# Output stores on two semaphores with four buffers, and two small VectorE operations less per tile, in the last stage of a four-layer kernel

**Trace summary.** How to read it: one execution, slowest core, us unless ns; L and a number is a source line. 1 busy time by engine, 2 the same in 40 slices (tenths; PEclk the granted TensorE clock), 3 DMA queues, 4 the chain that set the end, 5 groups by cost and what they waited for, 6 DMA issues and landing times.

```text
span 1706.6 us, 48158 instructions
## 1 busy us (share of the span) xinstructions
PE 1548.4 (91%) x15349; PEld 1480.0 (87%) x15350; DVE 1217.4 (71%) x2689; ACT 977.6 (57%) x1891; POOL 911.8 (53%) x824
## 2 busy tenths in 40 slices
PE   4889989988994799999999999999999999688996
PEld 2889989988893799999999999999999998587895
DVE  5567767767775487878787878787878787378765
ACT  3456456455652456565666666666666666356664
POOL 5455555555554556565656565656565653055433
PEclk9999999999996799999999999999999999899998
DMA  8321221222113424343434343434344340034322
GB/s 239 118 86 52 93 87 50 94 92 93 44 49 87 89 51 92 64 90 65 88 67 87 67 87 68 85 69 84 71 82 73 80 76 17 26 103 112 93 63 66
DMA packets 239607, 136.43 MB, mean 80 GB/s; under 512 B 156223, under 2 KB 228185, under 8 KB 239065
## 3 DMA queue, kind: packets, MB, share of 16 engines
q1 hardware_dynamic: 225689, 125.44, 32.2%
q10 hardware_dynamic: 13888, 10.62, 2.4%
HBM read 107.16 MB, written 28.84 MB: 80 GB/s over the span
## 4 chain that ended last, share of the span: by engine, by line
PE 71%; DVE 9%; issue 6%; ACT 4%; POOL 3%; ACTq 2%; SPq 2%; DMA 2%; DVEq 1%; POOLq 0%
PE ps L356 20%; PE ps L358 18%; PE ps L357 18%; PE ps L766 5%; PE ps L627 4%; DVE ht_h L1567 3%; PE ps L740 2%; PE ps L754 2%; DVE ht_l L1340 1%; DVE stats L1353 1%; ACT ps L1180 1%; PE ps L820 1%; POOL rstd L1933 1%; ACTq L1191 1%; PE ps L813 1%
## 5 line engine op out<-in xcount | busy, mean ns | idle before, releaser
L1340 DVE TENSOR_TENSOR hid_l<-hid,hid_h 128x512 fp32r<-128x512 f32 x264 | 186.9, 711 | 149.4 <-ACT hid_h L1109 81.2
L356 PE MATMUL ps<-xh,wc_hi 128*128 128x256 f32 x720 | 214.3, 298 | 28.0 <-DVE xl L1340 16.2
L357 PE MATMUL ps<-xl,wc_hi 128*128 128x256 f32 x720 | 207.2, 288 | 0.0
L358 PE MATMUL ps<-xh,wc_lo 128*128 128x256 f32 x720 | 207.2, 288 | 0.0
L1737 POOL TENSOR_TENSOR rstd<-vare,minus_half 128x2 f32<-128x2 f32 x99 | 82.3, 831 | 233.3 <-DVE vare L1362 233.3
L1023 ACT ACTIVATE hid<-ps,cols 128x256 f32<-128x256 f32 x272 | 114.1, 471 | 155.4 <-PE ps L358 155.4
L356 PE MATMUL ps<-wc_hi,hid_h 128*128 128x256 f32 (+1 forms) x680 | 199.3, 293 | 2.1 <-DVE hid_l L1340 2.1
L357 PE MATMUL ps<-wc_lo,hid_h 128*128 128x256 f32 (+1 forms) x680 | 196.0, 288 | 0.0
L358 PE MATMUL ps<-wc_hi,hid_l 128*128 128x256 f32 (+1 forms) x680 | 195.6, 288 | 0.0
L1883 POOL TENSOR_TENSOR stage<-stage,amax 128x1024 f32<-128x1024 f32 x64 | 122.1, 1908 | 115.4 <-DVE amax L1529 115.4
L356 PEld LDWEIGHTS ps<-xh,wc_hi 128*128 128x128 f32 x720 | 140.9, 196 | 43.0 <-DVE xl L1340 21.1
(11 more groups left out here) (276 smaller groups left out, 5104.7 us busy)
## 6 DMA issues: line engine op xcount, KB each, us to landing
stage<-fside_Bx16xSxS SPq DMA_DIRECT2D x124, 256.0 KB, 5.1
ada<-emb_dram SPq DMA_DIRECT2D x124, 128.0 KB, 2.9
xin<-x SPq DMA_DIRECT2D x144, 64.0 KB, 2.1
l_out<-yout SPq DMA_DIRECT2D x35, 256.0 KB, 2.3
out<-stage SPq DMA_DIRECT2D x140, 64.0 KB, 2.0
shared<-l_out ACTq DMA_DIRECT2D x34, 256.0 KB, 2.8
stage<-L_cond_Wi SPq DMA_DIRECT2D x8, 1024.0 KB, 5.0
stage<-L_cond_Wo SPq DMA_DIRECT2D x8, 1024.0 KB, 7.5
```

The lines of the kernel that those rows point to most:

```text
L356: pe.matmul(o, lhs[0], rhs[0], start=first, stop=False)
L357: pe.matmul(o, lhs[0], rhs[1], start=False, stop=False)
L358: return pe.matmul(o, lhs[1], rhs[0], start=False, stop=last)
L1340: return dve.tensor_tensor(out_t, whole, high.bitcast(F32), ALU.subtract)
```

**Starting point.**

- time, median of 3 runs: 1704.74 us (1702.23 to 1705.16)
- the profiled execution: 1708.45 us, span 1706.6 us
- granted TensorE clock, mean of the span: 0.962
- busy over the span: TensorE 91%, VectorE 71%, ScalarE 57%, GpSimd 53%
- TensorE, VectorE busy in 1520 to 1560 us (short tiles): 34.48, 34.48 of 40 us
- TensorE, VectorE busy in 1640 to 1680 us (long tiles): 39.45, 25.78 of 40 us
- from one GpSimd root to the next, first class (1518.19, 1522.57): 4.38 us
- the same, second class (1576.54, 1581.12): 4.58 us
- output store DMAs (four to a tile): 140, median 2.0 us from issue to landing

**Task.**

```python
out_nr  = gelu(x @ w1_nr  + b1_nr)  @ w2_nr  + b2_nr
out_tsr = gelu(x @ w1_tsr + b1_tsr) @ w2_tsr + b2_tsr
out_sr  = gelu(gelu(x @ w1_sr + b1_sr) @ w2_sr + b2_sr) @ w3_sr + b3_sr
out = where(c == 0, out_nr, where(c == 1, out_tsr, where(c == 2, out_sr, 0)))
y = x + out
mu = mean(y, -1);  var = mean((y - mu) ** 2, -1)
return (y - mu) * rsqrt(var + 1e-5) * gamma + beta
```

**Patch.** The y ring has four buffers instead of two. Stores of even and odd tiles count on two semaphores; SyncE's loop takes two stores a turn, and tells GpSimd that a buffer is free through a semaphore of its own. An odd number of stores is filled up with an empty one, to rows behind the output's. The negative mean, which this stage does not use, is no longer computed in it, and epsilon is added by GpSimd ahead of its root, with a wait on its own result.

```diff
-ROWS = B + QS
+ROWS = B + 2 * QS
...
-        y_ring = stage[:, :, 0:PAIRS * D]
+        y_ring = stage[:, 0, :].rearrange("p (b n) -> p b n", b=4)
...
-            def c_store(j):
+            def c_store(j, sem_out):
...
-                sp.wait_ge(s["c_out"], apart(sp, j * (16 * QS) + 3 * (16 * QS)))
                 sp.wait_ge(s["c_y"], j + 3)
                 sp.wait_ge(s["const_in"], 16)
-                store_quad(dst, ring(y_ring, (j + 1) % 2), out, s["c_out"])
+                store_quad(dst, ring(y_ring, (j + 1) % 4), out, sem_out)
...
-            with sp.Fori(0, n_c) as j:
-                c_store(j)
-            c_store(n_c)
+            n_two = sp.snap((n_c + 2) // 2)
+            with sp.Fori(0, n_two) as t:
...
+                c_store(t * 2, s["c_out_even"])
+                sp.wait_ge(s["c_out_odd"], apart(sp, t * (16 * QS) + 16 * QS))
+                sp.sem_inc(s["c_free"], 1)
+                c_store(t * 2 + 1, s["c_out_odd"])
+                sp.wait_ge(s["c_out_even"], apart(sp, t * (16 * QS) + 16 * QS))
+                sp.sem_inc(s["c_free"], 1)
             sp.wait_ge(s["c_x_in"], apart(sp, (n_c + LEAD) * 16))
-            sp.wait_ge(s["c_out"], apart(sp, (n_c + 4) * (16 * QS)))
+            sp.wait_ge(s["c_out_odd"], apart(sp, n_two * (16 * QS) + 16 * QS))
...
-                layer_stats(res, s["c_stat"], 2 * g + 4, s["c_var"], 1e-5)
+                for p in range(PAIRS):
+                    last = dve.bn_stats(stats[:, p, :], res[:, p, :])
+                last.then_inc(s["c_stat"], 1)
+                dve.wait_ge(s["c_stat"], apart(dve, g + 2))
+                for p in range(PAIRS):
+                    last = dve.bn_aggr(mv[:, p, :], stats[:, p, :])
+                last.then_inc(s["c_var"], 1)
                 dve.wait_ge(s["c_scaled"], g + 2)
+                dve.wait_ge(s["c_var"], g + 2)
...
                 pool.wait_ge(s["c_var"], apart(pool, g + 2))
+                pool.tensor_scalar(vare[:, :], mv[:, :, 1], 1e-5, None, ALU.add).then_inc(s["c_vare"], 1)
+                pool.wait_ge(s["c_vare"], apart(pool, g + 2))
                 pool.tensor_tensor(rstd[:, :], vare[:, :], minus_half[:, :], ALU.pow).then_inc(s["c_rstd"], 1)
...
-                pool.wait_ge(s["c_out"], apart(pool, (g + 3) * (16 * QS)))
-                pool.tensor_tensor(ring(y_ring, (g + 2) % 2), yscaled[:, :, :], row("L3_cond_beta"), ALU.add)\
+                pool.wait_ge(s["c_free"], apart(pool, g + 3))
+                pool.tensor_tensor(ring(y_ring, (g + 2) % 4), yscaled[:, :, :], row("L3_cond_beta"), ALU.add)\
                     .then_inc(s["c_y"], 1)
...
-            pool.sem_inc(s["c_out"], 3 * (16 * QS))
+            pool.sem_inc(s["c_free"], 4)
+            pool.sem_inc(s["c_out_odd"], 16 * QS)
...
             c_offset(g1 - 1)
+            pool.wait_ge(s["c_y"], apart(pool, g1 + 3))
+            pool.sem_inc(s["c_y"], 1)
```

More of the change, by code:

```diff
@@ L109, in constants @@
     put("slot", np.arange(A_SLOTS))
-    put("slot4", np.arange(A_SLOTS) % QS)
+    put("slot4", np.arange(A_SLOTS) % (2 * QS))
     put("quads", [-1.0] + [QS * j for j in range(1, NQ)])
@@ L175, in build @@
         dst_i = sb("dst_i", [1, 1, QS + C_SLOTS], I32)
-        dst_bytes = sb("dst_bytes", [1, C_TILES + 1, QS], U8)
+        dst_bytes = sb("dst_bytes", [1, C_TILES + 2, QS], U8)
         slot_i = sb("slot_i", [1, 2, B], I32)
@@ L334, in build @@
             c_x_in c_x c_xT c_xh c_xl c_fc1 c_fc1b c_gelu c_hi1 c_split1 c_mid c_wide c_hi c_split c_out_ps c_res c_stat c_var
-            c_rstd c_centred c_scaled c_y c_blank c_out_rows c_out gs_chain setup_ps""".split()
+            c_rstd c_centred c_scaled c_y c_blank c_out_rows c_out_even c_out_odd c_free c_vare gs_chain setup_ps""".split()
         sems = {}
@@ L582, in _ @@
             n_c = total(sp, 1)
-            with sp.Fori(0, n_c) as j:
-                c_store(j)
-            c_store(n_c)
+            n_two = sp.snap((n_c + 2) // 2)
+            with sp.Fori(0, n_two) as t:
+                t = nc.s_assert_within(t, 0, (C_TILES + 2) // 2 - 1,
+                                       skip_runtime_bounds_check_because="t is below half the number of stores")
+                c_store(t * 2, s["c_out_even"])
[4 more added lines that the diff above has]
+                sp.sem_inc(s["c_free"], 1)
             sp.wait_ge(s["c_x_in"], apart(sp, (n_c + LEAD) * 16))
-            sp.wait_ge(s["c_out"], apart(sp, (n_c + 4) * (16 * QS)))
+            sp.wait_ge(s["c_out_odd"], apart(sp, n_two * (16 * QS) + 16 * QS))
         @block.tensor
@@ L1298, in _ @@
                     then(dve.tensor_tensor(sempty, sempty, k("slot4")[0:1, :], ALU.mult))
-                    then(dve.tensor_scalar(dst_i[:, 0, 0:QS], k("slot")[0:1, 0:QS], float(B), None, ALU.add))
+                    then(dve.tensor_scalar(dst_i[:, 0, 0:QS], k("slot")[0:1, 0:QS], float(B + QS), None, ALU.add))
                     then(dve.scalar_tensor_tensor(dst_i[:, 0, QS:], srow[:, 0:C_SLOTS], float(B),
                                                   sempty[:, 0:C_SLOTS], ALU.add, ALU.add))
-                    rows_of = dst_i[:, 0, 0:(C_TILES + 1) * QS].rearrange("p (g q) -> p g q", q=QS)
+                    rows_of = dst_i[:, 0, 0:(C_TILES + 2) * QS].rearrange("p (g q) -> p g q", q=QS)
                     then(dve.tensor_copy(dst_bytes[:, :, :], rows_of))
```

**After the run.** The kernel needs nearly the same time, 0.5% more.

The changed kernel takes 1712.13 us (median of 5 runs, 1710.95 to 1715.33) against 1704.74 us: a ratio of 1.005, 95% interval 1.0037 to 1.0064, so it is slower by 6 to 11 us. The profiled execution took 1714.49 us, its span is 1712.7 us, the mean granted clock 0.963 (0.962 before). VectorE's busy time falls from 1217.4 to 1211.5 us, GpSimd's rises from 911.8 to 928.8 us, and the output store DMAs go from 140 to 144.

What follows compares the result with a forecast made beforehand. Short tiles were taken as bound by a loop across engines, long tiles by TensorE, the second class by stores. 2.3 + 0 + 1.6, about 4 us more, gave 1708.4 us, between 1703.5 and 1712.0.

Steps and rivals of the forecast that it cites:

- the loop statistics, root, scaling, copies, statistics: Short tiles: no single engine is full; this loop sets the period, 4.38 us a tile in the first class.
- The size of that step: Short tiles, aggregation's end to root's start: 0.65 us, 0.2 more per tile, 2.3 us over the first class's 11 tiles.
- the second class gains nothing: Second class of short tiles: GpSimd's 1.70 us store wait ends, but the lengthened loop also takes 4.58 us.
- long tiles, held by TensorE, would not move: Long tiles: TensorE is busy for 39.45 of 40 us, so the change moves nothing there.
- The end: Kernel's end: 35 stores become 36, the last one empty; the end moves by 1.4 us, 1.6 with loads of addresses.
- The way to the other side: Short tiles: GpSimd's operation and wait overlap, loop 0.1 us shorter, kernel 1702 us; faster by over 0.2% had chance 0.13.

**Why the prediction was right in its direction and wrong in its size.**

The main cause of the measured loss is the move of the variance to GpSimd: it closes the loop of each short tile later, 4.72 us instead of 4.38 in the first class and 4.58 in the second. With the variance put back on VectorE, and the rest of the change kept, the tiles were 4.38 us apart in both classes and the last stage 7.05 us shorter. The second cause is the empty store at the end: without it the last stage was 4.4 us shorter. The new stores by themselves gain: with the variance back on VectorE and no empty store the kernel took 0.9981 of the time before (0.9966 to 0.9997).

- That short tiles are held by the loop statistics, root, scaling, copies, statistics, and that two VectorE operations off it do not pay for one GpSimd operation on it: right. VectorE's two operations are gone from the stretch between the end of the statistics and the start of the root, yet it went from 0.44 us to 0.82.
- The size of that step failed. The prediction took an operation of 0.25 us, from another one of the same shape, and 0.23 us of own wait: 0.65 us in all, 0.2 more than before. The operation took 0.48 us, the step from VectorE 0.19 and the own wait 0.15; with 0.04 us off the root, that is 0.35 more per tile. From the first root to the twelfth, over 11 tiles, it came to 3.6 us, not 2.3. The traces point to the reason: the operation that the price was taken from (0.29 us, 26 us into the kernel) ran where VectorE did nothing, whereas the new one runs beside VectorE's multiplication by gamma and ended 0.08 to 0.10 us after the first half of it all 35 times. The Trainium skill ("GPSIMD Engine Reference", section 3.1, Elementwise — side-by-side cycle accounting) puts a dispatch in software, with two hops, in front of each GpSimd instruction and one in front of VectorE's. The trace does not show that this makes up the 0.48 us: a multiplication of the same shape took 0.19 us on GpSimd where VectorE was out of its way.
- That the second class gains nothing, since its wait for stores (1.70 us) goes as the loop grows: the mechanism was right, and its price followed from the same mis-sized step. It loses 0.14 us a tile, 1.0 us over the class. The gain hidden under it showed with the variance back on VectorE: 4.38 instead of 4.58 us.
- That long tiles, held by TensorE, would not move: right. Their roots stay 8.2 us apart in every kernel.
- The end failed as a sum. The prediction had 2.6 us for the empty store, 0.2 for loads of addresses, for which it gave no row, and 1.2 us back from the wait for the store before: 1.6 us. The runs showed 3.9: from the last y to the end it was 5.75 us before, 9.63 with the change, and 5.41 with the change but without the empty store. So that store cost 4.2 us, most of it 2.64 for its issues and 1.49 ahead of them, in which SyncE reads its addresses with no wait left to hide that in; and 0.3 us came back instead of 1.2, since the last real store still began 0.96 us after its y (1703.07 to 1704.03; 1.2 us before). The wait went, but by the program the reading of addresses had run beside it and stayed: from the issues of the store before to those of the last, SyncE needed 1.73 us, where it had needed 1.95.
- The way to the other side, overlap that shortens the loop by 0.1 us, did not come about: the root starts 0.15 us after the end of the variance operation, so the two only follow one another.

In sum the last stage is 8.9 us longer: about 4.7 us between the first and the last root of the short tiles (94.58 and 99.24 us), and 4.3 us from the last long tile's root to the end (19.28 and 23.61 us); the long tiles between are 0.1 us shorter. The measured medians differ by 7.4 us; the forecast was about 4, and the 1712.13 us lie just above the range that it gave (up to 1712.0).

**What to carry to other kernels.**

A small operation is not cheap where it is moved to an engine on the critical loop: price it by what the same engine needs there, from the end of its input to the start of its reader, and ask what the other engines do at that moment: the row that gave 0.25 us here ran where VectorE was idle, and beside VectorE's work the operation took 0.48. When a loop is unrolled by two, ask what the remainder costs: an empty turn at the end of a kernel runs with nothing to hide it, its address loads included. And a change in several parts may hide a gain: here the stores' part alone was worth 2.4 us of the stage, and the bundle lost 8.9.

**What the runs showed of the hardware that was not expected.**

The same 128x2 operations on GpSimd have no single price, and what VectorE does beside them goes with it. In the first layer of the kernel before, a multiplication on GpSimd (L1743) ran 35 times. The timeline of two of them, each with VectorE's operation beside it:

```profile
73.12 0.69 DVE L1340 TENSOR_TENSOR hid_l<-hid,hid_h 128x512 fp32r<-128x512 f32 x1
...
73.73 0.19 POOL L1743 TENSOR_TENSOR shift<-neg_mean,rstd 128x2 f32<-128x2 f32 x1
...
104.26 0.69 DVE L1340 TENSOR_TENSOR hid_l<-hid,hid_h 128x512 fp32r<-128x512 f32 x1
...
104.53 0.47 POOL L1743 TENSOR_TENSOR shift<-neg_mean,rstd 128x2 f32<-128x2 f32 x1
```

It took 0.19 to 0.20 us in the 27 cases in which VectorE's subtraction ended within 0.09 us of its start or VectorE did nothing, and 0.44 to 0.48 us in the 8 in which the subtraction ran on for 0.39 to 0.42 us; there it ended some 0.05 us after the subtraction. The new operation took 393 to 493 ns and ended 0.08 to 0.10 us after the first half of VectorE's multiplication by gamma all 35 times; as a TENSOR_TENSOR it took 378 to 476 ns and ended 0.05 to 0.06 us after it. What it takes with VectorE out of its way no run shows. The inverse root of this stage, in the kernel before, ended 0.16 us after the second half of that multiplication all 35 times, 0.95 us long the first time and 0.77 to 0.78 us after.

In the last, blank tile VectorE is held up by GpSimd. The timeline of the changed kernel; VectorE's rows cover its two halves, but for the one with x1, which is of a narrower window and shows the first alone:

```profile
1695.38 0.88 DVE L1706 SCALAR_TENSOR_TENSOR yout<-res,mv,rows 128x256 f32<-128x256 f32 x2
...
1698.08 1.26 POOL L1954 TENSOR_TENSOR stage<-xm,rows 128x512 f32 x1 [1.25 <-ACT xm L1234]
...
1698.47 1.16 DVE L1706 SCALAR_TENSOR_TENSOR yout<-res,mv,rows 128x256 f32<-128x256 f32 x1
...
1698.47 1.55 DVE L1706 SCALAR_TENSOR_TENSOR yout<-res,mv,rows 128x256 f32<-128x256 f32 x2
...
1699.31 0.39 POOL L1946 TENSOR_SCALAR vare<-mv 128x2 f32<-128x2 f32 x1
```

The multiplication by gamma takes 0.88 us as a rule and 1.55 us where it starts 0.39 us into GpSimd's 1.26 us add of beta. In the kernel before it was the negative mean that met the add: 0.71 us instead of 0.17, ending at 1697.19 when the add ended at 1697.16. In that kernel's second class the same operation took 0.36 to 0.39 us from 1570 us on, where the add, late for its store, had moved onto it, and ended 0.02 to 0.03 us after the add; in the first class it took 0.17. The Trainium skill ("Trainium Architecture — The Big Picture", section What this means for kernel authors) says that VectorE and GpSimd share a pair of ports under an exclusive lock. The ends that follow one another at 0.02 to 0.16 us, GpSimd's behind VectorE's and VectorE's behind GpSimd's, agree with it; no run took the overlap away by itself.
